# Eight score products ahead, the routing prologue's orders written out, and no clearing by GpSimd behind the scatters of token rows

## The diff under test

All eight score products come earlier in TensorE's order and go to four banks in place of one; the masked scores of groups 2 to 7 lie in the idle `hT` tile, and ScalarE copies two of them out of their banks. Context loads move ahead in the DMA order. The generated order of the prologue on TensorE, ScalarE and VectorE is written out call by call, with the shared products singly between. Only the first 8 of 28 `keep_warm` products stay. Groups 2 and 3 get their second normalisation from POOL. VectorE does the table constants that POOL cleared, and POOL no longer clears `spacer` behind a scatter of token rows. The diff, cut (of VectorE's order only the new one is shown, and of TensorE's the new one with the calls taken out at its start):

```diff
-    UNITS = 2 * HC
-    UNTIL = (7, 14, 20, 27, 33, 40, 46, 52)
-    LEAD = ((52, 54), (54, 56), (57, 58), (59, 60))
+    POWERS2 = 4
...
-        ps_s, ps_q, ps_n = bank[0], bank[1], bank[2]
+        ps_q, ps_n = bank[1], bank[2]
+        ps_s = [bank[0], bank[4], bank[7], bank[5], bank[0], bank[7], bank[0], bank[7]]
+        COPIED = (4, 5)
+        ps_warm = bank[3]
...
+        def masked(g):
+            return scores[:, g] if g < 2 else hT[:, g - 2]
+
+        def scored_in_bank_of(g):
+            return max((a for a in range(g) if ps_s[a] is ps_s[g]), default=None)
...
+            load_tokens(0)
+            load_tokens(1)
+            load_context(2)
+            sp.wait_ge(x_in[1], 16)
+            load_tokens(2)
+            load_context(3)
+            sp.dma_start(sw1[:, :], sw1T).then_inc(sw_in, 16)
+            sp.dma_start(sw2[:, :], sw2T).then_inc(sw_in, 16)
+            load_tokens(3)
+            load_context(4)
+            load_tokens(4)
...
-                chained(pool.memset(ones_s[:, :], 1.0))
-                chained(pool.memset(expert_step[:, :], 1.0))
-                chained(pool.memset(expert_step[:, :].rearrange("p (i e) -> p i e", e=E)[:, :, E - 1], float(1 - E)))
-                chained(pool.memset(expert_step[:, SEGMENTS - 1:], 0.0))
-                chained(pool.memset(starts[:, SEGMENTS:], float(E * REGION)))
-                chained(pool.memset(capped[:, 0:1], 0.0))
-                chained(pool.memset(pad[:, :, :], 0.0))
-                chained(pool.memset(pad[:, :, AT:AT + RANKED], -1.0))
+                pool.wait_ge(cleared, 1)
...
             norm2(0)
             norm1(2)
-            norm2(1)
             norm1(3)
             block_constants()
+            norm2(1)
             for g in range(GROUPS):
...
-                    if g < GROUPS - 1:
-                        pause()
+                    if (g, i) == (0, 1):
+                        norm2(2)
+                    elif (g, i) == (0, 6):
+                        norm2(3)
...
                     scatter_x(g, t, 1)
-                    pause()
                 elif b < FULL:
                     pause()
...
+            def copy_scores(g):
+                act.wait_ge(s_psum, g + 1)
+                act.activation(masked(g), ps_s[g][:, :], ACT.Copy).then_inc(scores_copied, 1)
...
+            centre_and_scale(0, 0)
+            centre_and_scale(0, 1)
+            tanh_gates()
+            centre_and_scale(1, 0)
+            centre_and_scale(1, 1)
+            copy_scores(4)
+            normalise(0, 0)
+            normalise(0, 1)
+            evacuate_nT(0)
+            copy_scores(5)
+            centre_and_scale(2, 0)
+            evacuate_strips(0)
+            centre_and_scale(2, 1)
+            shared_silu(0)
+            centre_and_scale(3, 0)
+            shared_silu(1)
+            shared_silu(2)
+            shared_silu(3)
...
+            dve.memset(ones_s[:, :], 1.0)
+            dve.memset(starts[:, SEGMENTS:], float(E * REGION))
+            dve.memset(capped[:, 0:1], 0.0)
+            dve.memset(expert_step[:, :], 1.0)
+            chained(dve.memset(pad[:, :, :], 0.0))
+            dve.memset(expert_step[:, :].rearrange("p (i e) -> p i e", e=E)[:, :, E - 1], float(1 - E))
+            chained(dve.memset(pad[:, :, AT:AT + RANKED], -1.0))
+            dve.memset(expert_step[:, SEGMENTS - 1:], 0.0).then_inc(cleared, 1)
...
             statistics1(0)
             statistics1(1)
             mask_scores(0)
             mask_scores(1)
+            mask_scores(2)
             residual(0)
+            statistics2(0)
             statistics1(2)
+            statistics1(3)
             residual(1)
+            mask_scores(3)
+            statistics2(1)
+            statistics1(4)
+            choose(0)
+            residual(2)
+            place(0)
+            statistics2(2)
+            mask_scores(4)
+            statistics1(5)
+            mask_scores(5)
+            norms(slice(4, 6), slice(1, 2)).then_inc(pairs_done, 1)
+            mask_scores(6)
+            residual(3)
...
+                if scored_in_bank_of(g) in COPIED:
+                    pe.wait_ge(scores_copied, COPIED.index(scored_in_bank_of(g)) + 1)
+                elif scored_in_bank_of(g) is not None:
+                    pe.wait_ge(scores_done, scored_in_bank_of(g) + 1)
...
+            def shared_up(i):
+                if i == 0:
+                    pe.wait_ge(sw_in, 32)
+                    pe.wait_ge(scores_done, 4)
+                pe.wait_ge(nT_done, i // HC + 1)
+                at_least(pe, sT_done, i - 1)
+                c = i % HC
+                pe.matmul(ps_sup[i % 2][:, :], sw1[:, c * P:(c + 1) * P], nT[:, group(i // HC)],
+                          start=True, stop=True).then_inc(sup_psum, 1)
+
+            def shared_down(g, t):
+                cols = slice(t * P, (t + 1) * P)
+                pe.wait_ge(sT_done, HC * (g + 1))
+                if (g, t) == (0, 0):
+                    pe.wait_ge(scores_done, 2)
+                if (g, t) == (1, 0):
+                    pe.wait_ge(scores_done, 8)
+                at_least(pe, shared_out, g - 1)
+                for c in range(HC):
+                    last = pe.matmul(ps_so[g][:, cols], sT[:, g % 2, c, cols], sw2[:, c * D:(c + 1) * D],
+                                     start=(c == 0), stop=(c == HC - 1))
+                if t == G - 1:
+                    last.then_inc(sdown_done, 1)
...
             keep_warm(8)
             score(0)
-            keep_warm(8)
             score(1)
+            score(2)
             apply_scores(0)
-            keep_warm(3)
+            score(3)
             apply_scores(1)
-            score(2)
-            keep_warm(5)
-                    keep_warm(4)
+            score(4)
+            score(5)
+            transpose_n(0)
+            score(6)
+            logit_strips(0)
+            shared_up(0)
+            logits(0)
+            shared_up(1)
+            apply_scores(2)
+            shared_up(2)
+            positions(0)
+            shared_up(3)
+            score(7)
+            shared_down(0, 0)
+            shared_down(0, 1)
+            transpose_n(1)
+            apply_scores(3)
+            shared_down(0, 2)
+            logit_strips(1)
+            shared_up(4)
+            logits(1)
+            shared_up(5)
+            shared_down(0, 3)
+            transpose_n(2)
...
-            shared_units(range(*LEAD[0]))
+            shared_down(LAST - 1, 0)
+            shared_down(LAST - 1, 1)
             transpose_rows(1)
-            shared_units(range(*LEAD[1]))
+            shared_down(LAST - 1, 2)
             up(0)
-            shared_units(range(*LEAD[2]))
+            shared_down(LAST - 1, 3)
             up(1)
-            shared_units(range(*LEAD[3]))
             for b in range(USED):
...
```

More of the change, by code:

```diff
@@ L102, in up_ahead @@
         return 2 if b < EARLY else 3
-    def units_before(b):
-        return range(61 + 2 * b, 62 + 2 * b) if b < 2 else range(0)
     LOADS = ((0, 1), (1, 2), (2, 4), (4, 6), (6, 8))
@@ L222, in flamingo_gated_moe @@
         pool_steps = sem("pool_steps")
+        cleared = sem("cleared")
         g_in = sem("g_in")
@@ L231, in flamingo_gated_moe @@
         scores_done = sem("scores_done")
+        scores_copied = sem("scores_copied")
         warm_ready = sem("warm_ready")
@@ L315, in second @@
             return g + 2, 0
-        def units_of(step):
-            return range(UNTIL[step - 1] if step else 0, UNTIL[step])
         block = stack.enter_context(nc.Block())
@@ L324, in _, with load_tokens, load_context @@
         def _(sp):
-            for i, (a, b) in enumerate(LOADS):
-                if i == 2:
-                    sp.wait_ge(x_in[1], 16)
+            def load_tokens(i):
+                a, b = LOADS[i]
                 sp.dma_start(xres[:, a * GW:b * GW], xP[:, a * GW:b * GW]).then_inc(x_in[i], 16)
[L329 to L333, removed]
+            def load_context(i):
+                a, b = LOADS[i]
+                sp.dma_start(kT[:, a * GW:b * GW], ctxT[:, a * GW:b * GW]).then_inc(ctx_in[i], 16)
+            load_tokens(0)
[9 more added lines that the diff above has]
+            load_tokens(4)
             for half in range(2):
@@ L542, in _, with centre_and_scale @@
             act.preload_act_table(ACT.Silu)
-            def centre_and_scale(g):
+            def centre_and_scale(g, half):
                 slot, kind = first(g)
@@ L550, in centre_and_scale, with normalise @@
                 at_least(act, attn_psum, g - 1)
-                for t in range(G):
+                for t in range(half * G // 2, (half + 1) * G // 2):
                     act.activation(q[:, g % 2, t * D:(t + 1) * D], xres[:, tile(g, t)], ACT.Identity,
                                    bias=shift[:, slot, kind, t:t + 1], scale=rstd[:, slot, kind, t:t + 1]).then_inc(q_done, 1)
-            def normalise(g):
+            def normalise(g, half):
                 slot, kind = second(g)
```

(269 more changed lines are left out.)

12 lines of the change are left out of this document (2 added, 10 removed).

## What the kernel has to compute

```python
def _L0_xattn_ref(Q, K):                        # K: context, 64 x 64 tokens of 128
    scores = jnp.einsum('btd,bsd->bts', K, K)
    scores = scores * mask[None, :, :]          # lower triangle
    return Q + jnp.einsum('bts,bsd->btd', scores, Q)

def _L0_ffn_ref(x, ...):                        # 8 experts, top 2, hidden 512
    shared = silu(x_flat @ shared_w1.T) @ shared_w2.T
    top_k_gates, top_k_idx = jax.lax.top_k(x_flat @ gate_w.T, 2)
    ...                                         # softmax over the two
    selected = sum over the two experts of gate * (silu(x_flat @ w1[e].T) @ w2[e].T)
    return shared + selected

x = x + tanh(g_xattn[0]) * _L0_xattn_ref(layernorm(x), ctx_1024)
x = x + tanh(g_ffn[0]) * _L0_ffn_ref(layernorm(x), ...)
```

## The kernel as it stood

| what | value |
|---|---|
| median of three runs | 240.0 us |
| profiled execution: its own time | 240.09 us |
| span in the profile | 238.3 us |
| TensorE (PE) busy | 226.6 us, 95% |
| POOL busy | 162.9 us, 68% |
| ScalarE (ACT) busy | 133.3 us, 56% |
| VectorE (DVE) busy | 117.0 us, 49% |
| granted TensorE clock | 1.00 in every stretch |

### Its profile

The page is one execution under the profiler, slowest core; times in us unless marked ns, Lnnn a source line. Parts: engine busy times, 40 slices in busy tenths (PEclk is TensorE's granted clock), DMA queues, the critical chain, the costliest instruction groups (busy, mean ns, idle before and its releaser), DMA issues.

```text
span 238.3 us, 6052 instructions
## 1 busy us (share of the span) xinstructions
PE 226.6 (95%) x1686; PEld 196.9 (83%) x1686; DVE 117.0 (49%) x532; ACT 133.3 (56%) x302; POOL 162.9 (68%) x260
## 2 busy tenths in 40 slices
PE   7989979998999999999999999999999999999982
PEld 3646757776775679999999999999999999999952
DVE  3697985988784358379713331122202221066423
ACT  2657467477666534655566565654565555655640
POOL 4757678888877885588877878888775455455630
PEclk9999999999999999999999999999999999999999
DMA  5896312112614664456677736576877776899953
GB/s 179 306 394 274 112 51 65 51 50 69 210 51 98 142 227 105 129 151 171 158 164 177 205 108 164 166 225 174 227 249 238 223 233 180 247 316 334 345 180 148
DMA packets 30175, 43.47 MB, mean 182 GB/s; under 512 B 5200, under 2 KB 16208, under 8 KB 29888
## 3 DMA queue, kind: packets, MB, share of 16 engines
q1 hardware_dynamic: 25248, 33.13, 48.1%
q0 software_dynamic: 4320, 9.41, 11.0%
q10 hardware_dynamic: 576, 0.54, 0.7%
HBM read 30.45 MB, written 12.62 MB: 181 GB/s over the span
## 4 chain that ended last, share of the span: by engine, by line
PE 80%; DVE 7%; ACT 6%; DMA 2%; issue 2%; POOL 1%; SPq 0%; POOLq 0%; DVEq 0%; ACTq 0%
PE bank L1110 26%; PE bank L1133 26%; PE bank L1024 9%; PE bank L1016 7%; PE bank L1084 3%; PE bank L1031 2%; PE bank L964 2%; ACT q L552 2%; DVE stats L665 2%; PE bank L954 2%; ACT n L562 2%; DMA q<-y_rows 1%; PE bank L979 1%; DMA y_rows<-y,dest 1%; DVE xres L708 1%
## 5 line engine op out<-in xcount | busy, mean ns | idle before, releaser
L521 POOL DMA_INDIRECT y_rows<-y,dest x71 | 69.5, 978 | 37.8 <-ACT y L633 26.0
L494 POOL DMA_INDIRECT expert_rows<-n,slot x64 | 62.8, 981 | 19.5 <-POOL spacer L500 11.9
L1133 PE MATMUL bank<-w,hT 128*128 x568 | 74.5, 275 | 0.0
L1110 PE MATMUL bank<-xT,w_ring 128*128 128x128 f32 (+1 forms) x432 | 73.9, 308 | 0.0
L1133 PEld LDWEIGHTS bank<-w,hT 128*128 128x128 f32 x568 | 71.3, 192 | 1.6
L627 ACT ACTIVATE hT<-bank 128x512 f32<-128x512 f32 x71 | 42.4, 597 | 35.6 <-PE bank L1110 35.6
L1110 PEld LDWEIGHTS bank<-xT,w_ring 128*128 128x128 f32 x432 | 59.3, 192 | 1.8
L895 DVE COPY xT<-bank 128x512 f32<-128x512 f32 (+2 forms) x19 | 12.4, 654 | 78.4 <-PE bank L1084 73.1
L633 ACT ACTIVATE y<-bank,gate 128x128 f32<-128x128 f32 x71 | 26.1, 368 | 21.3 <-PE bank L1133 21.2
L1024 PEld LDWEIGHTS bank<-sw,sT 128*128 128x128 f32 x224 | 28.7, 192 | 9.0 <-issue 8.9
L1024 PE MATMUL bank<-sw,sT 128*128 128x128 f32 x224 | 29.7, 276 | 0.0
(11 more groups left out here) (148 smaller groups left out, 215.0 us busy)
## 6 DMA issues: line engine op xcount, KB each, us to landing
w_ring<-in_w1T SPq DMA_DIRECT2D x54, 256.0 KB, 3.5
x_ring<-expert_rows SPq DMA_DIRECT2D x71, 72.5 KB, 2.4
w<-in_w2T SPq DMA_DIRECT2D x2, 1024.0 KB, 12.1
kT<-y_rows SPq DMA_DIRECT2D x8, 256.0 KB, 6.2
out<-xres SPq DMA_DIRECT2D x8, 256.0 KB, 3.9
nT<-y_rows SPq DMA_DIRECT2D x7, 256.0 KB, 5.1
xres<-in_xP SPq DMA_DIRECT2D x3, 512.0 KB, 6.5
kT<-in_ctxT SPq DMA_DIRECT2D x3, 512.0 KB, 7.0
```

Of the source, the lines that this page charges most:

```text
L494: pool.indirect_dma_start(out=x_dram[:, :], out_offset=bass.IndirectOffsetOnAxis(ap=slot[:, i, k:k + 1], axis=0), in_=n[:, i, :], in_offse ...
L521: pool.indirect_dma_start(out=y_dram[:, :], out_offset=bass.IndirectOffsetOnAxis(ap=dest[:, b:b + 1], axis=0), in_=y[:, j], in_offset=None ...
L1110: last = pe.matmul(ps_up(b)[:, j * width:(j + 1) * width], w1_ring[:, w % W_RING, c * P:(c + 1) * P], xT[:, s % X_SETS, i * P:i * P + widt ...
L1133: last = pe.matmul(ps_y(b), hidden(b, c), w2[:, ds(at + c * D, D)], start=(c == 0), stop=(c == HC - 1))
```

## Forecast, written ahead of the run

TensorE was taken to bound the kernel, with only the prologue to 89 us counting. 5.5 to 6 us by group 1's transposes plus 1 to 1.5 us of waits gave about 7 us: 233.0 us predicted, range 229.8 to 237.5.

## Timing with the edit

The edit saved 2.3% of the run time.

The changed kernel takes 234.33 us, the median of nine runs from 233.15 to 235.81; beside it the kernel before took 239.91 us, the median of ten. The ratio is 0.977 with a 95% interval of 0.974 to 0.980: 5.6 us, or 2.3%, faster. The time lies in the forecast range, 1.3 us above the predicted 233.0. The profiled execution took 233.95 us, with a span of 232.2 us in place of 238.3.

A forecast was written before the change was run, and what follows sets the result against it.

The forecast's parts named there:

- TensorE bounds the kernel, so that a gain in the prologue counts one for one: Prologue, to 89 us: only shortening it counts, one for one, as long as token rows are scattered in time.
- the 5.0 us of warming products come back once real work takes their places: TensorE's prologue: 20 of 28 warming products removed, 5.0 us less, replaced by score products and shared down-projections.
- 6.7 us more work is done ahead of group 1's transposes, and these come up to 1 us later: Prologue: 4.6 us of scores and 2.1 us of down-projections done by transposes formerly at 25.25 us; 5.5 to 6 us won.
- less waiting in the middle gives 1 to 1.5 us more: TensorE's waits for nT and tally, 4.0 us: finer mixing of shared products takes some 1 to 1.5 us.
- faster scatters move no end by themselves: POOL's prologue: without clearing, token-row scatters follow after 0.96 and 0.30 us, rows land before TensorE asks; no end moves.
- the clock might fall without warming: TensorE idle 7 to 15 us: clock falls to 1.2 GHz, gain gone, about 242 us; slower by over 0.2%: 0.09.

## Looking back

### Why the prediction was right, and where its steps were not

The main cause: score products and shared products now stand where 20 warming products stood, in places where TensorE would otherwise wait for data. TensorE does the same block and shared work with 5.0 us of warming products less in its prologue (8.6 us before, 3.6 after), and with 0.9 us less of waits. It reaches the end of the routed blocks 5.73 us earlier, and keeps all of that because the scatters of token rows became faster in the same change. With GpSimd's clearing put back behind those scatters, the changed kernel took 239.96 us, which is the time of the kernel before.

- **The forecast that TensorE bounds the kernel, so that a gain in the prologue counts one for one,** was right in the traces: the lead of 5.73 us stands at the end of the routed blocks. It was right on the condition that the forecast set, that the token rows are scattered in time.
- **The forecast that the 5.0 us of warming products come back once real work takes their places** was right. They are not worth it alone: without them and with no other work in their places the kernel before took 241.27 us, 0.6% more, and in its trace the step behind the last of them came only 0.24 us earlier. The granted clock was 0.95 and 0.87 there from 10 to 30 us.
- **The forecast that 6.7 us more work is done ahead of group 1's transposes, and these come up to 1 us later,** is the term that was mis-sized. It makes 5.7 to 6.7 us; the sum put it at 5.5 to 6. The work was there, but in the trace of the changed kernel the transposes came 1.93 us later (27.18 against 25.25 us), so 4.8 us were won by then. They were late for another reason than the one given, more work on VectorE: TensorE waited 2.4 us for context loads. This wait is partly chance. In two runs with the same order of loads and products up to there, one with the clearing put back and one with a new order at the end of the prologue, it was 1.4 and 0.9 us and the transposes came 0.9 and 0.8 us later, within the forecast. With 2 MB of weights loaded later the kernel took 232.99 us, with 1.2 us of that wait; since the wait also varies without that change, the runs do not show how much the later load did.
- **The forecast that less waiting in the middle gives 1 to 1.5 us more:** between group 1's transposes and the end of the routed blocks 0.9 us were won (5.73 less 4.8). The waits for nT and tally, 4.0 us, shrank to 0.4 us, far more than forecast, but 1.4 us of new ones (0.3 and 1.1) came at the end of the prologue, where the last routing products, and the register loads behind them, have no work beside them. With shared products put there the kernel took 230.95 us, 3.4 us less. At a like clock it is about 2.5 us, of which 1.8 are the waits of 0.4, 0.3 and 1.1 us; where the other 0.7 comes from is not shown.
- **The forecast that faster scatters move no end by themselves** held nearly to the letter, 239.88 us against 240.58 for the kernel before with only the clearing taken out, and was wrong in what it left out. In the kernel before, GpSimd's last scatter of token rows began at 140.03 us, the four row loads behind it were issued from 142.86 us, and the transposes that need them began at 147.67 us. With the clearing put back into the changed kernel, 4.4 us passed from the first of these loads to the last transpose that waited for them (141.78 to 146.16 us). By that, as an estimate, the chain of the kernel before had about half a microsecond to spare. A lead of 5.7 us on TensorE alone runs into it: TensorE waited 4.2 us for rows from 141 us on and then ran at a granted clock of 0.50 for some 6 us. The forecast looked at the first rows only, not at the last ones.
- **The forecast that the clock might fall without warming** was named as the way to the other side, with about 242 us. It did not come: in the traces of the changed kernel and of its four variants the granted clock is 1.00 in every stretch from 0 to 80 us. But the executions of the changed kernel spread with the clock, from 233.15 us at 0.998 to 235.81 at 0.984. With warming products put into its early waits the ratio to the kernel before was 0.975, as without them, and in that trace the clock was 0.77 and 0.89 from 80 to 90 us, behind the waits that end the prologue; in the trace of the changed kernel it stayed at 1.00 behind the same waits. The Trainium skill, "TensorE: Matmul & The Clock Gate", section "What's actually happening", says that the gate is set by how busy the array was recently. The trace with the clearing put back agrees: a clock of 0.50 behind 4.2 us of waits.

The predicted 233.0 us was 1.3 us low. The sum had about 7 us: 5.5 to 6 by group 1's transposes, where 4.8 were measured, and 1 to 1.5 behind them, where it was 0.9. The waits for context and at the end of the prologue, and the lower clock of some executions, were not in it.

Left open: how much of the 5.7 us the score products alone bring and how much the finer order of the shared products, and whether the earlier context loads, the constants on VectorE and the two normalisations on GpSimd bring or cost anything. No run parted them.

### What to carry to other kernels

When the bounding engine is made faster in one stretch, follow every other chain that it joins later, to its last transfer and not the first: here GpSimd's scatters were level with TensorE some 55 us behind the end of the prologue. TensorE's part without the faster scatters won nothing, and the faster scatters alone 0.3%. A filler product is no cost to be cut but a place for real work; cut without filling, it cost 0.6%. At a hand-over between phases, put independent products between the last small dependent ones: taking out 1.8 us of waits there went with 3.4 us in the median, about 2.5 at a like clock. Before a wait for a load is put down to a change, look at it in other executions with the same order: here it was between 0.9 and 2.4 us.

### What the hardware showed that was not expected

- Waits of 4.2 us in all, within 6 us, cost TensorE more than themselves: after them the granted clock stayed at 0.50 from 146 to 152 us, and four products took 2.04 us in place of 1.03.
- Waits of 0.42, 0.32 and 1.11 us within 2.3 us were followed by a lower clock in one execution (0.77 from 80 to 85 us) and by 1.00 in another of nearly the same order (0.42, 0.31 and 1.10 us).
- A scatter of 128 rows by GpSimd takes 0.96 us and its successor starts 0.30 us later at best, 1.26 us from start to start; a cleared tile of 0.20 us between two prologue scatters makes it 1.44 us. With the clearing the last token rows of the changed kernel were scattered from 138.82 us, without it from 132.84.
- In the changed kernel, 1.1 us pass between TensorE's last count and its next transposes for no wait that the profile names; they vanished when the two register loads stood ahead of other queued products. That it is the register loads, and not the waits beside them, was not tried apart.
